# Edge weights applied tile by tile on ACT and DVE in place of a weighing pass on POOL, in a four-layer graph network

## What was changed

The multiplication on POOL is dropped; POOL only signals that the batch has landed. ACT's one cast of 128x896 becomes seven of 128x128, each with the tile's column of weights as a scale by partition. DVE's one subtraction of 128x896 becomes seven operations of 128x128 which multiply the raw rows by the weight and subtract the high half. In the RGCN rounds POOL has one more wait, on GIN's weighings.

```diff
+        def edge_share(r):
+            return ew if rounds[r].kind == GCN else inv_e
...
-            def sage(r, src_d, rel, weight):
+            def sage(r, src_d, rel):
                 q = S[r]
                 if rel:
                     pool.wait_ge(types_stored, 16)
+                    wait(pool, S[3].weighed, BATCHES + 1)
...
-                    mine = raw[:, slot * BATCH:(slot + 1) * BATCH, :]
-                    share = weight[:, e * BATCH:(e + 1) * BATCH].unsqueeze(2).to_broadcast([P, BATCH, D])
-                    nc.gpsimd.tensor_tensor(mine, mine, share, ALU.mult).then_inc(q.batch_in.semaphore, 1)
+                    pool.sem_inc(q.batch_in.semaphore, 1)
...
-                    nc.scalar.activation(msg[:, bass.ds(e * BATCH, BATCH), 0:D],
-                                         raw[:, bass.ds((e % RING) * BATCH, BATCH), :], ACT.Copy).then_inc(q.hi_done.semaphore, 1)
+                    for j in range(BATCH):
+                        last = nc.scalar.activation(tile_ap(msg, e * BATCH + j, 0, D), tile_ap(raw, (e % RING) * BATCH + j),
+                                                    ACT.Copy, scale=edge_share(r)[:, bass.ds(e * BATCH + j, 1)])
+                    last.then_inc(q.hi_done.semaphore, 1)
...
-                    V.tensor_tensor(msg[:, bass.ds(e * BATCH, BATCH), D:2 * D],
-                                    raw[:, bass.ds((e % RING) * BATCH, BATCH), :],
-                                    msg[:, bass.ds(e * BATCH, BATCH), 0:D], ALU.subtract).then_inc(q.lo_done.semaphore, 1)
+                    for j in range(BATCH):
+                        last = V.scalar_tensor_tensor(
+                            out=tile_ap(msg, e * BATCH + j, D, 2 * D), in0=tile_ap(raw, (e % RING) * BATCH + j),
+                            scalar=edge_share(r)[:, bass.ds(e * BATCH + j, 1)], in1=tile_ap(msg, e * BATCH + j, 0, D),
+                            op0=ALU.mult, op1=ALU.subtract)
+                    last.then_inc(q.lo_done.semaphore, 1)
```

More of the change, by code:

```diff
@@ L769, in _ @@
                     all_stored(pool, r - 1)
-                sage(r, src_d, int(rd.kind == RGCN), ew if rd.kind == GCN else inv_e)
+                sage(r, src_d, int(rd.kind == RGCN))
         @block.scalar
```

## What the kernel has to compute

```python
# SAGE, three layers: a mean over the edges of each target
mean = segment_sum(h[src], dst) / maximum(cnt, 1.0)[:, None]
h = mean @ Wl + bl + h @ Wr                 # relu after the first two
# GIN, one layer
message = gelu(x[src] + edge_attr @ bond_W + bond_b) * edge_weight1
# GCN, two layers
norm = dinv[row] * ew * dinv[col]
agg = segment_sum(xw[row] * norm[:, None], col) + b
# RGCN, two layers
agg = segment_sum(einsum('ni,rio->rno', h, W)[etype, src], dst)
```

## Where the time went without the edit

| what | value |
|---|---|
| median of 3 runs | 5943.75 us |
| the profiled execution's own time | 5935.76 us |
| its span | 5934.0 us |
| PE busy | 4589.9 us (77%) |
| DVE busy | 3362.1 us (57%) |
| ACT busy | 2416.7 us (41%) |
| POOL busy | 1924.7 us (32%) |
| chain that ended last | PE 41%, issue 21%, DVE 14%, DVE's sequencer 7%, ACT 5%, DMA 3%, POOL 2% |

### Profiler output for the unedited kernel

How to read it: one execution, slowest core, us unless ns; L and a number is a source line. 1 busy time by engine, 2 the same in 40 slices (tenths; PEclk the granted TensorE clock), 3 DMA queues, 4 the chain that set the end, 5 groups by cost and what they waited for, 6 DMA issues and landing times.

```text
span 5934.0 us, 129573 instructions
## 1 busy us (share of the span) xinstructions
PE 4589.9 (77%) x25128; PEld 2955.3 (50%) x25129; DVE 3362.1 (57%) x10510; ACT 2416.7 (41%) x4967; POOL 1924.7 (32%) x1886
## 2 busy tenths in 40 slices
PE   5889688566768888866777477887688897788886
PEld 3555345233335555534455244454476674666672
DVE  4334234356645555546777477776455554677774
ACT  1333233244426777634655266564211111223332
POOL 5550663444114333006440343410333320423310
PEclk9999899888979999988888698899899999999998
DMA  3554466355424444324444255553333333333332
GB/s 104 174 172 152 150 219 215 105 157 165 148 83 135 146 148 146 126 91 132 154 150 129 77 187 185 189 183 124 110 118 123 123 114 122 94 117 123 116 99 92
DMA packets 443919, 815.61 MB, mean 137 GB/s; under 512 B 70872, under 2 KB 76818, under 8 KB 443828
## 3 DMA queue, kind: packets, MB, share of 16 engines
q1 hardware_dynamic: 389172, 697.28, 35.0%
q0 software_dynamic: 54656, 117.32, 7.6%
HBM read 480.10 MB, written 334.22 MB: 137 GB/s over the span
## 4 chain that ended last, share of the span: by engine, by line
PE 41%; issue 21%; DVE 14%; DVEq 7%; ACT 5%; another core or an unknown queue 4%; DMA 3%; SPq 2%; ACTq 2%; POOL 2%; POOLq 0%
PE p_agg L1115 7%; PE p_agg L1117 6%; PE p_edge L1102 5%; PE p_agg L1148 5%; PE p_tr L1102 4%; DVE onehot L1549 3%; PE p_wide L1235 2%; DVE stats L1636 2%; PE p_dense L1191 2%; PE p_agg L1141 2%; PE p_wide L1179 2%; ACT o L880 2%; DVE u L1675 2%; DVEq L1549 2%
## 5 line engine op out<-in xcount | busy, mean ns | idle before, releaser
L1115 PE MATMUL p_agg<-onehot,msg 128*128 128x512 f16 (+1 forms) x2848 | 1181.0, 415 | 742.0 <-DVE onehot L1549 436.3
L1549 DVE TENSOR_SCALAR onehot<-iota,dst_f,negbase 128x512 f16<-128x512 f16 (+1 forms) x2848 | 1058.0, 425 | 941.4 <-issue 395.6
L679 POOL DMA_INDIRECT raw<-node_s,src_i x980 | 967.5, 987 | 1776.3 <-DMA node_s<-o 697.7
L1117 PE MATMUL p_agg<-onehot,msg 128*128 128x512 f16 (+1 forms) x2848 | 1183.7, 416 | 12.7 <-issue 12.4
L1115 PEld LDWEIGHTS p_agg<-onehot,msg 128*128 x2848 | 288.9, 101 | 1111.5 <-issue 975.0
L679 POOL DMA_INDIRECT raw<-node_x,src_i x392 | 380.6, 971 | 636.4 <-DMA feature<-more_masked 300.6
L1148 PE MATMUL p_agg<-h_in,w 128*128 128x512 f32 x784 | 464.0, 676 | 106.6 <-DMA h_in<-feature 57.2
L880 ACT ACTIVATE o<-v_ring,nmr,rstd 128x128 f32 (+1 forms) x1176 | 472.2, 482 | 54.9 <-DVE nmr L1652 43.9
L1636 DVE BATCH_NORM_STATS2 stats<-v_ring 128x6 f32 (+1 forms) x1960 | 417.3, 279 | 48.7 <-DVE v_ring L1626 17.9
L1514 DVE SCALAR_TENSOR_TENSOR hid<-type_in,p_wide 128x512 f32<-128x512 f32 (+2 forms) x456 | 260.9, 618 | 296.1 <-PE p_edge L1102 166.5
L1117 PEld LDWEIGHTS p_agg<-onehot,msg 128*128 x2848 | 289.6, 102 | 254.1 <-issue 81.8
(11 more groups left out here) (260 smaller groups left out, 7833.1 us busy)
## 6 DMA issues: line engine op xcount, KB each, us to landing
node_s<-o SPq DMA_DIRECT2D x392, 256.0 KB
h_in<-feature SPq DMA_DIRECT2D x392, 256.0 KB
feature<-u SPq DMA_DIRECT2D x294, 256.0 KB
node_x<-o SPq DMA_DIRECT2D x294, 256.0 KB
res_in<-node_x SPq DMA_DIRECT2D x294, 256.0 KB
h_in<-node_s SPq DMA_DIRECT2D x196, 256.0 KB
h_t<-dinv_scratch SPq DMA_DIRECT2D x196, 256.0 KB
h_in<-in_x SPq DMA_DIRECT2D x98, 256.0 KB
```

What stands on the lines that cost most here:

```text
L679: nc.gpsimd.indirect_dma_start(out=raw[:, (e % RING) * BATCH + j, :], out_offset=None, in_=src_d, in_offset=bass.IndirectOffsetOnAxis(ap=s ...
L1115: nc.tensor.matmul(p_agg[:, a, :], tile_ap(msg, t, 0, D), oh, start=first, stop=True, skip_group_check=True)
L1117: return nc.tensor.matmul(p_agg[:, a, :], tile_ap(msg, t, D, 2 * D), oh, start=False, stop=True, skip_group_check=True)
L1549: return V.tensor_scalar(tile_ap(onehot, slot), iota[:, :], dst_f[:, bass.ds(t, 1)], negbase[:, bass.ds(it * 2 + a, 1)], ALU.subtract, ALU ...
```

## On the chip

Slower: a run takes 3.2% more time than it did.

The changed kernel takes 6130.14 us, the median of 10 runs (6125.95 to 6143.28), against 5944.66 us before: a ratio of 1.0315, with a 95% interval of 1.0297 to 1.0334. It is 185 us slower. The profiled execution took 6137.93 us, its span is 6136.1 us, against 5935.76 and 5934.0 us before.

What follows compares the result with a forecast made beforehand. The prediction held that POOL does not set the pace and that DVE and ACT are closer to the path. 88 us (GCN) plus 22 us (SAGE) less 9 us gave +101 us on 5943.75, so 6045 us, range 5955 to 6125.

Steps and rivals of the forecast that it cites:

- POOL's pass stands in slack: In the SAGE and GCN rounds, POOL's weighing of 1.70 us a batch holds nothing up except behind a round's first batches.
- the 9 us to be won at the round starts: At the five round starts, dropping POOL's weighing gives back some 1.7 us each, 9 us.
- DVE: seven pieces of 279 ns, 119 us in all: DVE's subtraction of 1103 ns a batch becomes seven pieces, 1.95 us: 0.85 us more, 119 us in all.
- ACT: seven casts of 389 ns, 249 us in all: ACT's cast of 944 ns a batch becomes seven, 2.72 us: 1.78 us more, 249 us over 140 batches.
- How much of the added work shows in the GCN rounds: six tenths, 88 us: In 56 GCN batches, with DVE 70% busy and PE waiting for one-hots, about six tenths shows: 88 us.
- How much shows in the SAGE rounds: a tenth, 22 us: In 84 SAGE batches, with DVE and ACT about a third busy, a tenth of the added work shows: 22 us.

## Looking back

### Why the prediction missed

The direction was right and the size too small: +101 us were forecast, +185 us measured, just above the range's end of 6125 us.

The main cause: DVE's work for each batch, in front of the one-hots that PE waits for, grew from one instruction of 1.09 us to seven that take 2.52 us back to back. Added alone to the kernel before, with POOL's pass kept, these seven pieces cost 150 us (ratio 1.0254, interval 1.0225 to 1.0283, on the chip where the whole change cost 185 us). With two whole-batch instructions in place of the seven, 2.48 us a batch, the changed kernel was only 17 us faster. ACT's seven casts added alone cost 59 us (1.0101). Together with the pass taken out they cost 185, so 24 us less than the sum of the two.

Step by step:

- *POOL's pass stands in slack.* Putting the pass back into the changed kernel left its ratio to the kernel before where it was (1.0294 against 1.0315, intervals overlapping, though on two chips), so nothing shows POOL as a bottleneck. But the 9 us to be won at the round starts don't show: the first round grew from 618.5 to 635.2 us, and with only the pass taken out the kernel took 6148.4 us against 6085.6. Why the bare absence costs 1.1% no run showed.
- *DVE: seven pieces of 279 ns, 119 us in all.* This term was mis-sized. The price came from a statistics instruction with one input; a piece with two inputs and a column of weights took 352 ns, and the total grew by 190 us. That small pieces cost more than one large one is the rule of the Trainium skill, VectorE: DVE Perf Modes, section on the TRN2 errata: SBUF latency is exposed between instructions, so many small tiles pay it each time. This trace agrees, with the reserve that the seven multiply as well as subtract: 896 columns cost 1103 ns in one subtraction, 2464 ns in seven pieces.
- *ACT: seven casts of 389 ns, 249 us in all.* The price held (390 and 387 ns), but successive casts overlap, and seven took 2.15 us from first start to last end, not 2.72. Against 0.95 us that is 1.2 us a batch, 168 us, where nothing interrupts them. In the first SAGE round something did: in 11 of 28 batches the seven took over 4 us. By such batches the average of all 140 is 2.72 us after all, which is luck. In busy time the casts grew by 176 us (186.8 + 121.0 in place of 132.2), so this term was too high where DVE's was too low, and by luck they cancel: 368 us of added work were priced for the two engines, 366 measured. The sum of the work is not what failed.
- *How much of the added work shows in the GCN rounds: six tenths, 88 us.* Measured 71 us.
- *How much shows in the SAGE rounds: a tenth, 22 us, since DVE and ACT are about a third busy there.* This is the step that failed: the three SAGE rounds grew by 117 us, or 1.40 us a batch, no less than the 1.28 us a batch of the busier GCN rounds. The third was read in the second SAGE round alone; in the third one DVE was busy 367.64 of 660.32 us (56%). And even where it holds, a busy share is an average over a round. DVE works in order, and when a batch comes up, the next one-hots stand behind it. With POOL's pass kept, DVE's pieces alone lengthened the three SAGE rounds by 63.6 us and ACT's alone by 39.1. Of the second SAGE round, 53.0 us longer, DVE's rows show where its time went. Of the kernel before (groups on DVE in that round; busy us, mean ns, idle before and its releasers):

```profile
L1549 DVE TENSOR_SCALAR onehot<-iota,dst_f,negbase 128x512 f16<-128x512 f16 (+1 forms) x356 | 133.9, 430 | 272.9 <-remote 100.5 <-PE p_agg L1148 77.4 <-issue 64.9
...
L1544 DVE TENSOR_TENSOR msg<-raw,msg x28 | 30.6, 1092 | 35.5 <-ACT msg L804 32.5 <-issue 1.5
```

and of the kernel after:

```profile
L1556 DVE TENSOR_SCALAR onehot<-iota,dst_f,negbase 128x512 f16<-128x512 f16 (+1 forms) x356 | 126.2, 412 | 224.0 <-PE p_agg L1152 82.2 <-issue 80.5 <-remote 31.7
...
L1549 DVE SCALAR_TENSOR_TENSOR msg<-raw,inv_e,msg x196 | 68.9, 352 | 108.3 <-issue 71.1 <-ACT msg L807 35.7
```

The pieces are busy 38.3 us longer, and DVE idles 72.8 us more ahead of them, nearly all of it "issue"; the one-hots give back 7.7 us of work and 48.9 us of waiting. DVE does nothing else in this round, so the balance of 54.5 us can only be the round's growth; it does not by itself show that DVE set the pace. Of the 111.1 us added at the pieces, 72.8 are not their work but idle time ahead of them. Little of it lies between the pieces of a batch: of the 71.1 us of "issue", 18.4 do, and the rest lies ahead of a batch's first piece. With two whole-batch instructions in place of the pieces the idle ahead of them was 57.1 us instead of 108.3, yet PE then waited 84.0 us for ACT in that round, which still made its seven casts.

What stays open: with the pass out and only DVE's pieces added, the kernel stood just 1.0% above before, twice (1.0106 and 1.0102), on chips where the kernel before takes some 6085 us; with the pass out and no pieces at all it stood there too (1.0109). There either set of pieces alone added nothing visible to the pass's absence, and both together, measured with the pass, stood at 1.0294. By rounds DVE's pieces did lengthen the third SAGE round there, from 678.6 to 707.4 us, but the second was 38 us shorter. That the pieces carry the loss by themselves is shown with the pass in place only.

### What to carry to other kernels

Before moving work off an engine that has slack, look at what stands behind the new work in program order on the engines that receive it: a third of busy time is no slack if the next product's operand queues behind the batch. Going from one large elementwise instruction to seven small ones to get a scale by partition more than doubled the time on DVE and on ACT (1.09 to 2.52 us, 0.95 to 2.15 us). On DVE the split is not the whole of it, as the seven also take over the multiplication; two whole-batch instructions for both steps took 2.48 us. Idle time ahead of the new instructions can come to more than their work (72.8 beside 38.3 us in one round). Price a small instruction by one of the same kind and number of inputs, not by the nearest in size.

### What the hardware showed beyond that

POOL's pass slowed DVE. All one-hots, and DVE's subtractions, of the kernel before (one line's instructions; ns min/median/max):

```profile
L1549 DVE TENSOR_SCALAR onehot<-iota,dst_f,negbase x2848: 382/408/2605, 47.2 to 5916.2; 128x512 f16<-128x512 f16 x154, 128x512 f16 x36
...
L1544 DVE TENSOR_TENSOR msg<-raw,msg x140: 1074/1093/2618, 52.1 to 3980.6; - x140
```

The pieces with the pass kept:

```profile
L1549 DVE SCALAR_TENSOR_TENSOR msg<-raw,inv_e,msg x588: 333/351/2526, 52.5 to 1649.0; - x196
```

and without the pass, in the changed kernel:

```profile
L1549 DVE SCALAR_TENSOR_TENSOR msg<-raw,inv_e,msg x588: 350/352/400, 50.9 to 1700.6; - x196
```

The longest piece falls from 2526 to 400 ns once the pass is gone. In the kernel before, 41 one-hots overlapped a weighing (one of them GIN's) and took 1244 ns on average, the other 2807 took 413. That is 34 of the 40.8 us by which the one-hots became cheaper after the change. The Trainium skill, SBUF — State Buffer, in its practical consequences of the shared ports, says that a DVE instruction with two SBUF inputs, or in a two-port mode, contends with GpSimd, and that in such a mode whichever issues second is blocked. The traces agree, with up to 2.2 us added to one instruction. It does not explain why the two sets of pieces, added alone beside the pass (150 and 59 us), come to more than the whole change: with the pass put back beside both sets the ratio was no higher (1.0294). And the freed time by itself made no kernel here faster.

Register instructions of the sequencers, usually under 0.1 us, took some 0.7 us or twice that in places. ACT's casts after the change (ns min/median/max), and one batch of them in the first SAGE round (timeline):

```profile
L807 ACTq FUSED_REGOPS  x1960: 3/74/1395, 46.7 to 4149.9; - x196
```

```profile
208.31 1.53 ACT L807 ACTIVATE msg<-raw,inv_e  x4 [1.42 <-issue]
210.77 0.40 ACT L807 ACTIVATE msg<-raw,inv_e  x1 [0.94 <-issue]
212.26 0.40 ACT L807 ACTIVATE msg<-raw,inv_e  x1 [1.08 <-issue]
213.63 0.40 ACT L807 ACTIVATE msg<-raw,inv_e  x1 [0.97 <-issue]
```

Ahead of the fifth, sixth and seventh cast ACT is idle for about 1 us each, while its sequencer runs register instructions of some 0.7 us. POOL was issuing gathers during 56% of the time of such slow instructions, and during 25% of the span; whether the gathers cause them was not tried.
